# Selective scan: diagonals of B built ahead in the projections, the lower bound of the decay shared by ScalarE and VectorE

## The diff under test

The diagonals are built in the projections, for all three parts of B (8 GpSimd multiplies of 128 partitions x 816 elements in each of the four turns), stored in HBM and loaded in the scan beside u, with 24 loads for half a block where there were 12, and none of B. GpSimd's multiply in the scan goes. The lower bound of the decay is shared: for 32 of the 64 streams ScalarE computes Relu(10 - a * delta) and later, per step, Exp(. - 10) over 512 elements in place; for the other 32 VectorE takes the maximum, over 512 elements, in the step that uses it and not one step ahead.

```diff
@@ projections @@
+    dg = [sb(f"pj_dg{b}", [P, SUB, 3 * NS, W1], BF16) for b in range(B)]
+    mask = sb("pj_mask", [P, W1], BF16)
...
+            def diagonals(i, b):
+                pool.wait_ge(b_lo, i * B + b + 1)
+                for a in range(SUB):
+                    pool.tensor_tensor(dg[b][:, a], mask[:].unsqueeze(1).broadcast_to([P, 3 * NS, W1]),
+                                       bt[b][:, a].rearrange("p s n -> p (s n)").unsqueeze(2)
+                                       .broadcast_to([P, 3 * NS, W1]), ALU.mult).then_inc(dg_done, 1)
...
                 rests(i, 0)
-
+                for b in range(B):
+                    diagonals(i, b)
+
+            pool.wait_ge(late_weights, 16 * len(late_loads))
             turn(0, True)
...
@@ projections, sync turn @@
-                    sp.wait_ge(b_lo, i * B + b + 1)
-                    for part in range(3):
-                        sp.dma_start(scr["bt"][part, b, ...], bt[b][:, :, part]).then_inc(bc_stored[b], 16)
...
                 store_ut(i, 0)
+                for b in range(B):
+                    sp.wait_ge(dg_done, (i * B + b + 1) * SUB)
+                    for part in range(3):
+                        sp.dma_start(scr["dg"][part, b, ...], dg[b][:, :, part * NS:(part + 1) * NS, :]...)\
+                          .then_inc(bc_stored[b], 16)
@@ selective_scan @@
-EXPS_AT = [0, 0, 6, 5, 5, 6, 5, 5, 6, 5, 5, 6, 5, 5, 0, 0]
+DECAYS_AT = [0, 0, 4, 4, 4, 6, 5, 5, 6, 5, 5, 6, 5, 5, 4, 0]
+FLOOR_AT = {14: (16,), 15: (17, 18, 19, 20), 0: (5, 6, 7, 8), 1: (9, 10, 11, 12), 2: (13,), 3: (14,), 4: (15,)}
+NFL = 2 * NS
...
-    bt = [sb(f"sc_bt{q}", [6 * CH, NC_, B, NS], BF16) for q in range(2)]
+    diag = [sb(f"sc_diag{v}", [6 * CH, NC_ // 2, B, NS * W1], BF16) for v in range(2)]
-    diag = [sb(f"sc_diag{j}", [6 * CH, NS, W1], BF16) for j in range(4)]
...
+            def load_u(k, v):
+                for j, (part, other) in enumerate(KCUT):
+                    for b in range(B):
+                        sp.dma_start(diag[v][j * CH:(j + 1) * CH, :, b, :], scr["dg"][other, b, ...])...
                         sp.dma_start(ut[v][j * CH:(j + 1) * CH, :, b, :], scr["ut"][part, b, ...])...
...
+                    if x < NFL:
+                        act.activation(out, step, ACT.Relu, scale=decay[:, x:x + 1], bias=ten[:]).then_inc(exp_done, 1)
+                    else:
+                        act.activation(out, step, ACT.Exp, scale=decay[:, x:x + 1]).then_inc(exp_done, 1)
+
+            def floors(k, u, h):
+                if h == 0:
+                    act.wait_ge(exp_done, k * NSTR + NFL)
+                own = ring_v[:, u * NC_ + h // 2, h % 2, 0:NFL, 1:]
+                act.activation(own, own, ACT.Exp, bias=minus_ten[:]).then_inc(floor_done, 1)
...
-                own = ring_v[:, u * NC_ + h // 2, h % 2, :, 1:]
+                own = ring_v[:, u * NC_ + h // 2, h % 2, NFL:, 1:]
                 dve.tensor_scalar(own, own, DA_MIN, None, ALU.max).then_inc(clip_done, 1)
...
-                    if h < NH2 - 1:
-                        clip(k, u, h + 1)
-                    elif not last:
-                        clip(k + 1, 1 - u, 0)
+                    clip(k, u, h)
                     if not (first and h == 0):
                         norm(s - 1, 1 - b)
...
                     dve.wait_ge(clip_done, s + 1)
+                    dve.wait_ge(floor_done, s + 1)
...
-                    if not (last and h >= NH2 - 2):
-                        pool.wait_ge(clip_done, s + 3)
+                    if not (last and h == NH2 - 1):
+                        pool.wait_ge(clip_done, s + 2)
                     pool.tensor_tensor(g, g, own, ALU.mult).then_inc(c_done, 1)
```

More of the change, by code:

```diff
@@ L187, in projections @@
     bc_stored = [sem(f"pj_bc_stored{b}") for b in range(B)]
-    ct_first = sem("pj_ct_first")
+    ct_first, dg_done = sem("pj_ct_first"), sem("pj_dg")
     M2 = B * MI
@@ L191, in projections @@
     loads = [(w_in, w["in_w"]), (b_in, w["in_b"]), (w_cv, w["cv_w"]), (b_cv, w["cv_b"])]
-    late_loads = [(w_bc, w["bc_w"]), (b_bc, w["bc_b"]), (w_dt, w["dt_w"]), (b_dt, w["dt_b"])]
+    late_loads = [(w_bc, w["bc_w"]), (b_bc, w["bc_b"]), (w_dt, w["dt_w"]), (b_dt, w["dt_b"]), (mask, w["mask"])]
     with nc.Block() as block:
@@ L242, in turn @@
                       .then_inc(bc_stored[b], 16)
-                    sp.wait_ge(b_lo, i * B + b + 1)
-                    for part in range(3):
-                        sp.dma_start(scr["bt"][part, b, bass.ds(i * BLK, BLK), :].rearrange("(a p) n -> p a n", p=P),
-                                     bt[b][:, :, part]).then_inc(bc_stored[b], 16)
                     if b == 0:
@@ L250, in turn @@
                 store_ut(i, 0)
+                for b in range(B):
+                    sp.wait_ge(dg_done, (i * B + b + 1) * SUB)
+                    for part in range(3):
+                        sp.dma_start(scr["dg"][part, b, bass.ds(i * BLK, BLK), :].rearrange("(a p) n -> p a n", p=P),
+                                     dg[b][:, :, part * NS:(part + 1) * NS, :].rearrange("p a n w -> p a (n w)"))\
+                          .then_inc(bc_stored[b], 16)
             for tile, src in loads:
@@ L501, in selective_scan @@
     decay = sb("sc_decay", [P, NSTR])
-    tiny = sb("sc_tiny", [P, 1])
-    mask = sb("sc_mask", [6 * CH, W1], BF16)
+    ten, minus_ten, tiny = sb("sc_ten", [P, 1]), sb("sc_minus_ten", [P, 1]), sb("sc_tiny", [P, 1])
     ident = sb("sc_ident", [P, P])
@@ L521, in selective_scan @@
     consts, a_done, cleared, zero_done = (sem(f"sc_{n}") for n in "consts a cleared zeroed".split())
-    in_d, in_b = ([sem(f"sc_in_{n}{q}") for q in range(2)] for n in "db")
+    in_d = [sem(f"sc_in_d{q}") for q in range(2)]
     in_u, in_c = ([sem(f"sc_in_{n}{q}") for q in range(2)] for n in "uc")
-    diag_done, fed, scan_done, head_done = (sem(f"sc_{n}") for n in "diag fed scan head".split())
+    fed, scan_done, head_done = (sem(f"sc_{n}") for n in "fed scan head".split())
     sq_done, ss_done, lg_done, scl_done = (sem(f"sc_{n}") for n in "sq ss lg scl".split())
-    exp_done, clip_done, c_done, y_mm, y_out = (sem(f"sc_{n}") for n in "exp clip cmul y_mm y_out".split())
+    exp_done, floor_done, clip_done, c_done, y_mm, y_out = (
+        sem(f"sc_{n}") for n in "exp floor clip cmul y_mm y_out".split())
     stored = [sem(f"sc_stored{q}") for q in range(2)]
     end_in, end_head, end_mul, end_mm, end_out = (sem(f"sc_end_{n}") for n in "in head mul mm out".split())
-    IN_U, IN_B = 6 * B * 16, 6 * B * 16
+    IN_U = 2 * 6 * B * 16
     def turns(eng, turn):
@@ L550, in load_d @@
                   .then_inc(in_d[q], 16)
-            def load_b(k, q):
-                for j, (_, part) in enumerate(KCUT):
+            def load_u(k, v):
+                for j, (part, other) in enumerate(KCUT):
                     for b in range(B):
[L555 to L561, removed]
+                        sp.dma_start(diag[v][j * CH:(j + 1) * CH, :, b, :],
+                                     scr["dg"][other, b, bass.ds(k * TB + v * (TB // 2), TB // 2), :]
+                                     .rearrange("(c t) n -> t c n", t=CH)).then_inc(in_u[v], 16)
                         sp.dma_start(ut[v][j * CH:(j + 1) * CH, :, b, :],
@@ L586, in turn @@
                     store(k - 1, 1 - u)
-                if more(k, 2):
-                    sp.wait_ge(diag_done, (k + 1) * NH2)
-                    load_b(k + 2, u)
                 if more(k, 1):
@@ L596, in _ @@
             sp.dma_start(decay[:], w["a_log"]).then_inc(consts, 16)
-            sp.dma_start(mask[:], w["mask"]).then_inc(consts, 16)
             sp.dma_start(ident[:], w["ident"]).then_inc(consts, 16)
             load_d(0, 0)
-            load_b(0, 0)
             load_u(0, 0)
@@ L605, in _ @@
             load_d(1, 1)
-            load_b(1, 1)
             for b in range(B):
@@ L625, in feed @@
                 v, c, b = h // NC_, h // 2, h % 2
-                s = k * NH2 + h
-                pe.wait_ge(diag_done, s + 1)
                 if h % NC_ == 0:
@@ L634, in feed @@
                         mm = pe.matmul(inp[b][:, x:y], ut[v][:, c % (NC_ // 2), b, d * P:(d + 1) * P],
-                                       diag[h % 4][:].rearrange("p n w -> p (n w)")[:, x - lo:y - lo],
+                                       diag[v][:, c % (NC_ // 2), b, x - lo:y - lo],
                                        start=True, stop=True)
@@ L670, in turn @@
                         sums(k, u, 0, done, done + SUMS_AT[h])
-            pe.wait_ge(consts, 48)
+            pe.wait_ge(consts, 32)
             feed(0, 0, 0, 0)
@@ L695, in decays @@
                             act.wait_ge(y_mm, (k - 2) * 8 + 4 + d + 1)
-                    act.activation(ring_v[:, u * NC_:(u + 1) * NC_, :, x, 1:],
-                                   dl[u][:, d].rearrange("p b (c t) -> p c b t", t=CH), ACT.Exp,
-                                   scale=decay[:, x:x + 1]).then_inc(exp_done, 1)
```

(34 more changed lines are left out.)

## The computation

```python
Bmat, Cmat = jnp.split(xc @ x_proj_w.T + x_proj_b, 2, axis=-1)
delta = jnp.clip(jax.nn.softplus(xc @ dt_proj_w.T + dt_proj_b), 0.0001, 10.0)
A = -jnp.exp(A_log)
flags = jnp.arange(L) % 16 == 15
def step(h, inp):
    d_t, B_t, C_t, x_t, flag = inp
    dA = jnp.exp(jnp.clip(d_t[..., None] * A, -10.0, 0.0))
    dBx = d_t[..., None] * B_t[:, None, :] * x_t[..., None]
    h = dA * h + dBx
    hn = jnp.maximum(jnp.linalg.norm(h, axis=-1, keepdims=True), 1e-06)
    h = jnp.where(flag, h * jnp.where(hn > 10.0, 10.0 / hn, 1.0), h)
    y_t = jnp.sum(C_t[:, None, :] * h, axis=-1) + D * x_t
    return (h, y_t)
```

## Where the time went without the edit

| what | before |
|---|---|
| median time | 3482.77 us |
| profiled execution: its time, its span | 3486.39 us, 3484.7 us |
| busy over the span: TensorE, VectorE, ScalarE, GpSimd | 2553.6, 2246.1, 1620.4, 1364.5 us |
| last store of the projections issued, first scan instruction | 396.31 us, 438.19 us |
| scan instruction (L777), 256 of them | 615.7 us |
| maximum (L748), 256 | 241.2 us |
| GpSimd times C (L821), 256 | 560.2 us |
| decays (L696), 1,024 | 446.1 us |

### Profiler output for the unedited kernel

The page is one execution under the profiler, slowest core; times in us unless marked ns, Lnnn a source line. Parts: engine busy times, 40 slices in busy tenths (PEclk is TensorE's granted clock), DMA queues, the critical chain, the costliest instruction groups (busy, mean ns, idle before and its releaser), DMA issues. The chain is left out here.

```text
span 3484.7 us, 50911 instructions
## 1 busy us (share of the span) xinstructions
PE 2553.6 (73%) x14867; PEld 1517.7 (44%) x14955; DVE 2246.1 (64%) x3649; ACT 1620.4 (47%) x3281; POOL 1364.5 (39%) x1064
## 2 busy tenths in 40 slices
PE   6888347777777777435753999899899997438994
PEld 3333136776676677333320333333333332435662
DVE  6555289999999997264444777677677772431222
ACT  3333557666767661122210566566566666301220
POOL 0111168888888885552550121221221222240003
PEclk9999669999999999767875999999999998758997
DMA  3333345454545442721333010110110100341013
GB/s 123 111 110 110 89 73 87 82 85 79 85 82 85 79 79 42 263 84 67 111 103 91 9 33 25 55 33 25 55 33 25 54 5 5 111 160 39 32 33 109
DMA packets 362446, 258.07 MB, mean 74 GB/s; under 512 B 196288, under 2 KB 317504, under 8 KB 361376
## 3 DMA queue, kind: packets, MB, share of 16 engines
q1 hardware_dynamic: 353424, 238.74, 27.2%
q0 software_dynamic: 8848, 17.18, 1.6%
HBM read 166.32 MB, written 89.53 MB: 73 GB/s over the span
## 5 line engine op out<-in xcount | busy, mean ns | idle before, releaser
L1458 DVE TENSOR_REDUCE at_pmx<-at_p 128x1 f32<-128x512 f32 (+3 forms) x1280 | 725.4, 607 | 300.7 <-PE at_p L1314 148.9
L1437 ACT ACTIVATE at_p<-at_p 128x1024 f32<-128x1024 f32 (+3 forms) x640 | 543.7, 893 | 272.0 <-PE at_p L1380 148.0
L821 POOL TENSOR_TENSOR sc_ring<-sc_ring,sc_ct 128x1024 f32<-128x1024 f32 x256 | 560.2, 2188 | 213.8 <-DVE sc_ring L748 212.8
L777 DVE TENSOR_TENSOR_SCAN sc_ring<-sc_ring,sc_inp 128x1088 f32<-128x1088 f32 x256 | 615.7, 2405 | 0.0
L650 PE MATMUL sc_py<-sc_ring,sc_ident 128*128 128x128 f32 x4096 | 559.5, 294 | 3.1 <-POOL sc_ring L821 3.1
L1314 PE MATMUL at_p<-at_k,at_q 96*128 96x512 bf16 (+3 forms) x1280 | 432.0, 366 | 149.5 <-DMA at_v<-scr_v 74.9
L650 PEld LDWEIGHTS sc_py<-sc_ring,sc_ident 128*128 128x128 f32 x4096 | 522.2, 205 | 3.9 <-POOL sc_ring L821 3.3
L696 ACT ACTIVATE sc_ring<-sc_dl,sc_decay 128x256 f32<-128x256 f32 x1024 | 446.1, 499 | 24.4 <-DMA sc_dl<-scr_dl 18.6
L634 PE MATMUL sc_inp<-sc_diag,sc_ut 96*128 96x272 bf16 (+4 forms) x1536 | 183.2, 257 | 293.4 <-POOL sc_diag L806 219.5
L1294 POOL TENSOR_TENSOR at_first<-at_ob,at_rec 128x512 f32<-128x512 f32 x32 | 40.7, 1271 | 816.1 <-ACT at_rec L1420 816.1
L1314 PEld LDWEIGHTS at_p<-at_k,at_q 96*128 96x128 bf16 x1280 | 115.7, 97 | 541.6 <-DVE at_pmx L1458 418.3
(11 more groups left out here) (229 smaller groups left out, 3606.6 us busy)
## 6 DMA issues: line engine op xcount, KB each, us to landing
sc_ct<-scr_ct SPq DMA_DIRECT2D x64, 512.0 KB, 17.2
sc_ut<-scr_ut SPq DMA_DIRECT2D x384, 64.0 KB, 3.3
scr_ut<-pj_ut SPq DMA_DIRECT2D x24, 512.0 KB, 4.0
scr_zs<-pj_zs SPq DMA_DIRECT2D x8, 1024.0 KB, 4.5
scr_xc<-pj_xc SPq DMA_DIRECT2D x8, 1024.0 KB, 5.0
scr_dl<-pj_dl SPq DMA_DIRECT2D x8, 1024.0 KB, 4.5
sc_dl<-scr_dl SPq DMA_DIRECT2D x16, 512.0 KB, 20.6
scr_ys<-sc_ys SPq DMA_DIRECT2D x16, 512.0 KB, 17.8
```

Of the source, the lines that this page charges most:

```text
L777: dve.tensor_tensor_scan(flat, flat, inp[b][:, 0:WS], 0.0, ALU.mult, ALU.add).then_inc(scan_done, 1)
L821: pool.tensor_tensor(g, g, own, ALU.mult).then_inc(c_done, 1)
L1437: act.activation(pt[n % 2][:, 2 * s:2 * s + 2, dk * P:], p2[s][:, :, dk * P:], ACT.Exp, scale=float(HD) ** -0.5).then_inc(e_done, 1)
L1458: dve.tensor_reduce(pmx[:, qb % 2, a, j, kc:kc + 1], p1[j % 2][:, 0:width], AX.X, ALU.max)\
```

## A guess before measuring

It took VectorE to bound the scan before, with the limit moving to ScalarE at 54 us a block. Its terms, -42 - 8 + 8 + 4 = -38 us, gave 3445 us, range 3400 to 3488.

## Timing with the edit

Change in run time: +2.5%.

The changed kernel takes 3569.36 us (median of four runs, 3568.98 to 3569.83) where the kernel before took 3482.74 us (median of four): a ratio of 1.025, with a 95% interval of 1.0233 to 1.0268. It is slower by 87 us.

What follows compares the result with a forecast made beforehand.

Steps and rivals of the forecast that it cites:

- The limit moves to ScalarE, 54 us a block: Scan: VectorE could do a block in 49 us, ScalarE needs 51 to 53 with waits; 54 us a block taken.
- The queue's cycle at 53 to 55 us: Scan's sync queue: 24 small loads for 12, less 12 of B, about 6 us more, cycle near 53 to 55 us.
- a tail only: Scan: late ScalarE holds up VectorE's reduction, late C and dl loads add; 57.5 us a block, 3495 us; slower: chance 0.11.
- The maximum of 512 elements at 0.4 us: Scan, VectorE: estimated 0.4 us for 512 elements alone, saving about 0.5 us a step, 8 us a block.
- ScalarE's exponential of 512 elements: Scan, ScalarE: 16 added exponentials per block at an estimated 0.6 us each, 10 us a block.
- The diagonals hidden in GpSimd's idle time, 8 us: Projections: 32 diagonals, 16 us for each of four turns; three hide in idle GpSimd time, the last delays about 8 us.
- -42 and -8 us in the scan: Scan: 3 us less over 14 blocks, 42 us, and about 8 us in the last block, which builds no decays.
- +8 for the projections: Projections: the last turn's diagonals delay the final remainders of u and the stores, about 8 us.
- +4 for the scan's start: Scan's start: more loads ahead of the second block's steps, 4 us more.
- -38 us: Whole kernel: the sum of -42, -8, +8 and +4 us, giving 3445 us.

## Looking back

### Why the prediction was wrong

**The main cause.** The change put 24 small loads where 12 stood on the only queue that issues the scan's DMAs, 48 a block instead of 36. That filled the queue: the scan went to its pace of 60.8 us a block (973.3 us from the first to the last scan instruction, against 928.6), while VectorE, which had been busy 99 to 100 of 100 us, was busy 87 to 95. With the same bytes in half as many loads the scan took 870.2 us and the kernel 0.9937 of the time before instead of 1.025; and cutting the old kernel's loads in two, with nothing else touched, made it slower by 4.1%. The scan and its start are 48 of the 83 us by which the profiled executions differ; the other 35 us were lost in the projections, as told below.

**The limit moves to ScalarE, 54 us a block.** The prediction had VectorE able to do a block in 49 us and ScalarE, with 48 us of work and its waits, as the new limit. That is right once the queue is out of the way: with half as many loads of the same bytes a block took 54.4 us, VectorE was busy for 50 of them and ScalarE for 49, and 55.6 of VectorE's 56.8 idle us between 600 and 1300 us were waits for ScalarE's squares. The scan then took 58 us less than before, where 50 were forecast. With the shared bound alone in the kernel before, a block took 56.4 us and the kernel 0.993 of its time. It did not show in the changed kernel, since another limit came first.

**The queue's cycle at 53 to 55 us.** This is the step that failed. The prediction named the queue, called it mostly busy, counted about 6 us more for it and took 54 us a block. The measured cycle was 60.8. The dozen loads at 5.6 us that it scaled from stood at the queue's easiest place, with nothing large in front; the other dozen of u of the same block took 9.1. After the change each group of 24 directly follows a 512 KB transfer; between 574 and 1353 us its first load alone takes 2.9 to 5.4 us, and the group 14.4 to 17.6, 15.7 in the mean. The sum of the entries of one old block (48.9 us of 56.5) plus two times 15.5 in place of 5.6, 9.1 and 5.7 us gives 59.5 us, an estimate made with hindsight: the trace before had the 9.1, but not the 15.5.

**What a full queue costs.** The prediction had it as a tail only (late loads of C and delta adding to a late ScalarE, 3495 us). C is the last of each group; GpSimd waited 187.6 us for it, 25 times. Then it multiplied without a pause, across VectorE's maxima, and their mean was 769 ns instead of 479 with C in time. That is 74 of the 103 us between the two scans. Most of the rest is VectorE's idle time, 9.8 of 100 us against 8.1 between 600 and 1300 us, about 25 us of the scan by estimate. This says where VectorE's time went under a full queue; no run took the late C away and left the queue full, so it is not shown how much of the loss the longer maxima cause by themselves.

**The prices of single instructions.** The maximum of 512 elements at 0.4 us was right for one that runs alone (0.42 us). ScalarE's exponential of 512 elements took 0.71 us where 0.6 was estimated, and the Relu of 256 elements, with a bias, 0.59 us where the exponential without one took 0.50; the prediction had no term for that, and it did not decide the outcome.

**The diagonals hidden in GpSimd's idle time, 8 us.** This is the second step that failed: it was 35 us. The multiply's duration was right (1.95 us forecast, 2.04 the median), and GpSimd was idle there, but VectorE was not. While a diagonal multiply runs, VectorE's instructions that work on SBUF alone take about as long as it does: 1.97 and 1.81 us instead of 0.69 and 0.42. VectorE grew by 33 us in all; with the multiplies cut to 3 of 48 columns they were back, and the scan's first load came 31.9 us earlier. The prediction had the evidence (in the scan before, the maximum took 0.98 us beside a diagonal multiply, 0.67 alone), used it in the scan and left it out in the projections. The Trainium skill, "SBUF — State Buffer", section "Who interferes with whom", says that VectorE and GpSimd share a pair of SBUF ports as an exclusive lock held for the whole instruction, and names VectorE's fast copy and tensor-scalar modes and operations with two SBUF inputs as those that take part. The trace agrees: in the projections both kinds took the time of a multiply, and the tensor-scalar that reads PSUM stayed at 0.74 us in the middle of a run of multiplies.

**The sum.** -42 and -8 us in the scan became +44.7; +8 for the projections became +35.4; +4 for the scan's start was 3.4. The rest of the program did not move (-0.6). So -38 us became +83 in the profiled executions.

### What to carry to other kernels

Count the issuing queue as an engine: add up its entries over one period, and scale a group of loads by one that stands at the same place behind the same transfers. In these runs a small load cost its issue whatever it carried, so lay data out so that one load fetches several pieces before adding loads to a queue with a few microseconds to spare. When work moves to an idle engine, ask what its neighbour runs at that time: GpSimd's idle time beside a busy VectorE was not free here.

### What the hardware showed that was not expected

- The issue of a small load mostly took 0.3 to 0.5 us for 34 KB and 64 KB, and the same for the joined loads of twice the size. The first one behind a 512 KB transfer took 2.9 to 5.4 us in the changed kernel (574 to 1353 us), and a dozen of 4 KB behind one 8.6 to 10.4 us in the kernel with cut loads (580 to 1390 us), where a dozen issued after a pause of the queue took 5.7 to 7.2 in the kernel before (559 to 1255 us).
- A faster scan went with a busier set of DMA engines (share 0.67 to 0.71 at 54.4 us a block), a slower one with an idler set (0.40 at 66.8 us a block): the queue that issues can be the limit while the engines that move data are less than half busy.
- The Trainium skill, "DMA: Bandwidth & Descriptors", section "Issuing engines are not separate DMA queues", says that transfers started by different engines run on the same 16 DMA engines, and that starting them from several engines only saves the time it takes to initiate them. That time is what lacked here; no run here issued the scan's loads from a second engine.
